# Attention on one core: the products of the probabilities with the values go to the end of each slot of TensorE's order

## The chip, the core and the metric

The kernel runs on one NeuronCore of a Trainium2 chip. Five engines work at once, each through its own list of instructions in the written order: TensorE (PE; its weight loads are shown apart as PEld), VectorE (DVE), ScalarE (ACT), GpSimd (POOL) and SyncE (SP), which here issues most transfers. An instruction starts when those ahead of it on its engine and the semaphores that it waits for allow it. The metric is the device time of one execution in microseconds (us).

## The reference

For x of 8 batches with 512 rows of 512 columns, each row is normalised to xn. Then s = attention(xn) (16 heads of 32 columns, softmax over all 512 rows), g = silu(mixture of experts(xn)), and the result is x + s * g. Attention in short:

```
q, k, v = split(xn @ Wqkv.T + b)
attn    = softmax(q @ k.T / sqrt(32))      per head, 512 x 512
s       = (attn @ v) @ out_w.T + out_b
```

## The kernel before, in words

Three phases follow one another: tokens (normalisation, router, shared expert), experts, and attention. The change is in the last one, `attention_phase`.

Attention works on 32 groups g (8 batches b with 4 groups j of 4 heads). A group has eight slots s = 0 to 7, two for each head: `pair` 0 (even s) and `pair` 1 (odd s), each with half of the keys. So there are 256 slots; each engine's list has one `step` a group and in it a loop over s. In a slot TensorE issues:

- **sc** (`scores`, L1579): two matmuls that make the scores of this slot into the one tile `sc`. They wait until the exponential of the slot before has read it.
- **pv** (`weigh_values`, L1590): four matmuls of the probabilities made two slots earlier (high parts `p_hi`, low parts `p_lo`) with the values.
- **mx** (`scores_for_max`, L1568): two matmuls of scores of the next group into the one tile `mx`, of which VectorE takes the row maxima (`neg_max`, L1394). They wait until the maxima of the slot before have been read out.
- in slot 1 a transpose of maxima (`turn_maxima`, "max1", L1557), which needs its bank `aux[0]` back from the x0 product of slot 0;
- **aux**: a half product x0 to x3 in slots 0, 1, 2 and 7 (twelve matmuls of 256 columns, L1550 or L1603), or half of the q or k product in slots 3 to 6 (six of 512 columns, L1540);
- in slot 5, at the end, the other transpose ("max0").

The way of one slot's probabilities: ScalarE takes the exponential (`probs`, L1279); `p_hi` is a rounded copy, by VectorE in even slots (L1401) and by ScalarE in odd ones (L1285); GpSimd subtracts it to make `p_lo` (L1509). There are two buffers of each, one per pair, so the copy of slot s overwrites the one of slot s-2, which pv reads in slot s. Both copies wait for that:

```python
dve.wait_ge(exp_done, 2 * unit + pair + 1)
dve.wait_ge(pv_done, 2 * unit + pair - 1)
dve.tensor_copy(p_hi[pair][:], probs[pair][:]).then_inc(phi_done[pair], 1)
```

VectorE's list of a slot is: outputs of the half product of the slot before (L1424 and L1428, or L1387), in some slots `normalise` (L1413), `qk_low` (L1377) and `ctx_low_part` (L1417); then in even slots `p_hi`; then `maxima` (L1394); then in even slots `ctx_sum` of a finished head (L1407); in slot 1 `max_low` (L1382), which gives `aux[0]` back and for which ScalarE must have made `neg_hi` (L1267).

ScalarE's list of a slot is: small copies, the exponential, in even slots two reads of `pv` (L1292, L1295), in odd slots `p_hi`, in slot 1 `neg_hi`. Once a batch, after slot 5 of group j = 0, comes `open_gate`: a table load, a silu over the batch's gate tile and another table load (L1318, L1319).

Nothing is planned at run time: the order is the one written out in `step`.

Of the kernel before, what the change touches and what calls it, by code (L numbers as in the profile page):

```python
# [20 lines left out]
GH = P // HD  # L21
G = H // GH
# [999 lines left out]
def attention_phase(nc, consts, w_hi, w_lo, xT_hi, xT_lo, qk_bias, v_bias, o_bias, xT, x, acc_rows, out):  # L1022
# [10 lines left out]
    with ExitStack() as ctx:  # L1033
# [80 lines left out]
        def product(j, n):  # L1114

            nth = 4 * j + n - 3
            if j == 0 and n < 3:
                return "v", 0, 1, n + 1
            if 0 <= nth < 2 * TT:
                return "out", -1, nth % 2, nth // 2  # L1120
            if j == 3 and n == 3:
                return "v", 1, 1, 0
            return "v", 1, 0, nth - 2 * TT

        def has(b, j, use):
            if not isinstance(b, int):
                return use[0] != "t"
            g = G * b + j
            if use[0] == "x":
                return 0 <= b + product(j, int(use[1]))[1] < B  # L1130
            if use[0] == "t":
                return g == G * B - 1
            return g + {"max1": 0, "max0": 1, "q": 2, "k": 2}[use] < G * B

        def earlier(b, j, use, bank=None):

            if not isinstance(b, int):
                per = 32 if bank is None else 16
                return per * b + (earlier(3, j, use, bank) - 3 * per)
            names = list(BANK)  # L1140
            count = sum(bank in (None, at) for at in PROLOGUE)
            for step in range(G * b + j + 1):
                for name in names if step < G * b + j else names[:names.index(use)]:
                    count += has(step // G, step % G, name) and bank in (None, BANK[name])
            return count
# [5 lines left out]
        def turn(b, j, use):  # L1151

            return earlier(b, j, use, BANK[use])
# [378 lines left out]
        def _(pe):  # L1532
            def turned_product(a, c, bank, free, part=None):

                if part != 1:
                    pe.wait_ge(aux_read[bank], free)
                cols = slice(a * D + c * P, a * D + (c + 1) * P)
                for k in range(KT) if part is None else range(2 * part, 2 * part + 2):
                    for q, (w, xt) in enumerate(((w_hi, xT_hi), (w_lo, xT_hi), (w_hi, xT_lo))):
                        last = pe.matmul(aux[bank][:], w[:, k, cols], xt[:, k, :],  # L1540
                                         start=(k == 0 and q == 0), stop=(k == KT - 1 and q == 2))
                if part != 0:
                    last.then_inc(aux_done, 1)

            def v_product(half, s, bank, free):
                pe.wait_ge(aux_read[bank], free)
                cols = slice(2 * D + half * W2, 2 * D + (half + 1) * W2)
                for k in range(KT):
                    for q, (xt, w) in enumerate(((xT_hi, w_hi), (xT_lo, w_hi), (xT_hi, w_lo))):
                        last = pe.matmul(aux[bank][:, 0:W2], xt[:, k, s * P:(s + 1) * P], w[:, k, cols],  # L1550
                                         start=(k == 0 and q == 0), stop=(k == KT - 1 and q == 2))
                last.then_inc(aux_done, 1)
# [7 lines left out]
            def scores_for_max(g, g2, h, tp):  # L1560
                if h % 2 == 0 and tp == 0:
                    pe.wait_ge(stacked[h // 2], 16 * 6 * (g + 1))
                index = 2 * GH * g + 2 * h + tp
                if not isinstance(index, int) or index > 0:
                    pe.wait_ge(mx_read, index)
                for n in range(2):
                    at = slice((2 * tp + n) * P, (2 * tp + n + 1) * P)
                    last = pe.matmul(mx[:, n, :], stack[0][g2][0:K3, h, at], stack[1][g2][0:K3, h, :],  # L1568
                                     start=True, stop=True)
                last.then_inc(mx_done, 1)  # L1570

            def scores(unit, g, g2, h, pair):
                if pair == 0 and h % 2 == 0:
                    pe.wait_ge(neg_stacked[h // 2], 32 * (g + 1))
                if not isinstance(unit, int) or unit > 0 or pair > 0:
                    pe.wait_ge(exp_done, 2 * unit + pair)
                for n in range(2):
                    at = slice((2 * pair + n) * P, (2 * pair + n + 1) * P)
                    last = pe.matmul(sc[:, n, :], stack[1][g2][:, h, at], stack[0][g2][:, h, :],  # L1579
                                     start=True, stop=True)  # L1580
                last.then_inc(sc_done, 1)

            def weigh_values(unit, c, h, pair):
                pe.wait_ge(plo_done, 2 * unit + pair + 1)
                if pair == 0 and (not isinstance(unit, int) or unit > 1):
                    pe.wait_ge(ctx_added, unit - 1)
                first = 2 * (h % 2)
                for n in range(2):
                    for q, part in enumerate((p_hi, p_lo)):
                        last = pe.matmul(pv[h % 2][0:VW, :], v_cols[c // 2][:, 2 * pair + n, (c % 2) * 2 + h // 2, first:first + 3, :]  # L1590
                                         .rearrange("p b d -> p (b d)"),
                                         part[pair][:, n, :], start=(pair == 0 and n == 0 and q == 0),
                                         stop=(pair == 1 and n == 1 and q == 1))
                last.then_inc(pv_done, 1)

            def out_product(b, half, tt, bank, free):
                pe.wait_ge(aux_read[bank], free)
                if tt == 0 and half == 0:
                    pe.wait_ge(clo_done, G * (b + 1))
                cols = slice(3 * D + half * W2, 3 * D + (half + 1) * W2)  # L1600
                for k in range(KT):
                    for q, (cp, w) in enumerate(((ctx_hi, w_hi), (ctx_lo, w_hi), (ctx_hi, w_lo))):
                        last = pe.matmul(aux[bank][:, 0:W2], cp[:, k, tt * P:(tt + 1) * P], w[:, k, cols],  # L1603
                                         start=(k == 0 and q == 0), stop=(k == KT - 1 and q == 2))
                last.then_inc(aux_done, 1)
# [14 lines left out]
            def step(b, j):  # L1620
                g = G * b + j
                first = isinstance(b, int) and g == 0

                def half_product(n):
                    use = f"x{n}"
                    if not has(b, j, use):
                        return
                    kind, ahead, half, at = product(j, n)
                    if kind == "v":
                        v_product(half, at, BANK[use], turn(b, j, use))  # L1630
                    else:
                        out_product(b + ahead, half, at, BANK[use], turn(b, j, use))

                for s in range(2 * GH):
                    h, pair = divmod(s, 2)
                    unit = GH * g + h
                    scores(unit, g, j % 2, h, pair)
                    if h > 0 or not first:
                        weigh_values(unit - 1, j if h > 0 else (j - 1) % G, (h - 1) % GH, pair)
                    if s == 0:  # L1640
                        scores_for_max(g, j % 2, GH - 1, 1)
                    elif follows(b, j, 1):
                        scores_for_max(g + 1, (j + 1) % 2, (s - 1) // 2, (s + 1) % 2)
                    if s == 1:
                        turn_maxima(g, 1, BANK["max1"], turn(b, j, "max1"))
                    if s in SLOT_OF_X:
                        half_product(SLOT_OF_X[s])
                    for a, use in enumerate("qk"):
                        if s in (2 * a + 3, 2 * a + 4) and has(b, j, use):
                            if s == 3 and j == 2:  # L1650
                                pe.wait_ge(x_turned, 32 * (b + 1))
                            turned_product(a, (j + 2) % G, BANK[use], turn(b, j, use), s - 2 * a - 3)
                    if s == 5 and has(b, j, "max0"):
                        turn_maxima(g + 1, 0, BANK["max0"], turn(b, j, "max0"))

# [99 lines left out]
```

## Time and profile before

| what | us |
|---|---|
| median of 3 runs | 1737.67 (1736.32 to 1739.3) |
| the profiled execution, its own time | 1739.06 |
| its span in the profile | 1737.2 |
| TensorE busy in the span | 1493.7 (86%) |
| GpSimd, VectorE, ScalarE busy | 1104.0, 1180.4, 1034.0 |

Outside the span lie 1739.06 - 1737.2 = 1.9 us. The attention phase is the second half of the span: its first sc starts at 819.8 us, its last pv ends about 1710 us. Matmuls overlap: one of 512 columns is shown with 0.40 us, while the next starts 0.23 us after it. So TensorE's pace is read from starts, and its busy share only tells where it was never without work.

### The profile page before, as it was taken

How to read it: one execution, taken by the hardware profiler on the slowest of the kernel's cores; microseconds unless marked ns; L12 is line 12 of the kernel's file. 1: busy time of each engine (PE TensorE's matmuls, PEld its weight loads, DVE VectorE, ACT ScalarE, POOL GpSimd, SP SyncE). 2: the span in 40 equal slices, each digit the busy share in tenths (PEclk: the TensorE clock that was granted, in tenths of full speed). 3: DMA queues.
4: the chain of work that ended last, by engine and by line, in shares of the span. 5: the costliest groups of instructions: out<-in, count | busy, mean ns of one | idle time of the engine just before them, and what ended most of it. 6: DMA issues, size and time to landing. Idle time of an engine off the chain costs nothing.

```text
span 1737.2 us, 25018 instructions
## 1 busy us (share of the span) xinstructions
PE 1493.7 (86%) x7584; PEld 1192.2 (69%) x7584; DVE 1180.4 (68%) x1868; ACT 1034.0 (60%) x1449; POOL 1104.0 (64%) x692
## 2 busy tenths in 40 slices
PE   3988998882887888846999999999999999999986
PEld 2767777762776767735767777777777877777754
DVE  5566666661667666523777887877878778788783
ACT  2333333332666666621778687786787877877773
POOL 2344444445687787740766877866768767687784
PEclk9999999996999899877999999999999999999997
DMA  6244444446877777853353552534534526245241
GB/s 239 75 149 153 153 152 150 149 155 206 257 207 213 217 213 206 254 146 63 57 132 64 126 130 48 147 87 92 138 65 106 124 58 172 53 118 133 44 134 54
DMA packets 113486, 236.20 MB, mean 136 GB/s; under 512 B 30960, under 2 KB 31984, under 8 KB 108064
## 3 DMA queue, kind: packets, MB, share of 16 engines
q1 hardware_dynamic: 98848, 213.87, 43.1%
q0 software_dynamic: 14592, 21.76, 5.5%
q8 instruction: 24, 0.39, 0.1%
q14 instruction: 22, 0.18, 0.0%
HBM read 123.12 MB, written 61.64 MB: 106 GB/s over the span
## 4 chain that ended last, share of the span: by engine, by line
PE 40%; DVE 6%; issue 4%; ACT 3%; DMA 1%; POOL 1%; SPq 0%; DVEq 0%; POOLq 0%; ACTq 0%
PE pv L1590 10%; PE aux L1540 9%; PE mx L1568 6%; PE sc L1579 5%; PE aux L1550 5%; PE aux L1603 4%; DVE neg_max L1394 2%; DVE p_hi L1401 2%; ACT probs L1279 1%; ACT gate L1318 1%; DVE norm L1413 1%; POOL p_lo L1509 1%; DVE ctx_sum L1407 1%; PE aux L1557 1%; ACT L1319 1%
## 5 line engine op out<-in xcount | busy, mean ns | idle before, releaser
L1509 POOL TENSOR_TENSOR p_lo<-probs,p_hi 128x1024 fp32r<-128x1024 f32 x256 | 620.1, 2424 | 264.1 <-DVE p_hi L1401 162.0
L1279 ACT ACTIVATE probs<-sc 128x1024 f32<-128x1024 f32 x256 | 261.7, 1022 | 110.8 <-PE sc L1579 105.9
L1394 DVE TENSOR_REDUCE neg_max<-mx 128x2 f32<-128x1024 f32 x256 | 311.0, 1215 | 21.8 <-PE mx L1568 19.8
L1590 PE MATMUL pv<-p_hi,v_cols 128*96 128x512 f32 x512 | 206.0, 402 | 7.1 <-POOL p_lo L1509 7.0
L966 PE MATMUL gup<-xt,gu_hi 128*128 128x320 f32 x512 | 160.9, 389 | 56.7 <-POOL gu_lo L800 53.2
L1590 PE MATMUL pv<-p_lo,v_cols 128*96 128x512 f32 x512 | 204.6, 400 | 0.0
L1568 PE MATMUL mx<-k_stack,q_stack 96*128 96x512 f32 x512 | 169.7, 414 | 27.9 <-DVE neg_max L1394 22.5
L1401 DVE CAST p_hi<-probs 128x1024 fp32r<-128x1024 f32 x128 | 122.4, 956 | 95.0 <-ACT probs L1279 85.9
L1579 PE MATMUL sc<-q_stack,k_stack 98*128 98x512 f32 x512 | 167.1, 408 | 19.1 <-ACT probs L1279 16.2
L966 PEld LDWEIGHTS gup<-xt,gu_hi 128*128 128x128 f32 x512 | 112.1, 219 | 68.7 <-issue 64.5
L288 POOL DMA_INDIRECT slot_table<-entry,slot_no x128 | 126.2, 986 | 43.6 <-issue 43.6
L1568 PEld LDWEIGHTS mx<-k_stack,q_stack 96*128 96x128 f32 x512 | 95.9, 195 | 70.8 <-DVE neg_max L1394 34.4
L1285 ACT ACTIVATE p_hi<-probs 128x1024 fp32r<-128x1024 f32 x128 | 135.8, 1061 | 5.8 <-PE pv L1590 1.6
L968 PE MATMUL gup<-xt,gu_lo 128*128 128x160 f32 x512 | 129.0, 252 | 0.0
L1540 PE MATMUL aux<-xT_hi,w_hi 128*128 128x512 f32 x256 | 103.9, 406 | 22.3 <-PEq L641 21.2
L822 POOL DMA_INDIRECT acc_rows<-ys,ids_s x64 | 103.3, 1615 | 22.2 <-issue 20.6
L572 PE MATMUL gu<-xT_hi,sw_hi 128*128 128x512 f32 x256 | 106.8, 417 | 9.2 <-DVE lg_sum L519 9.2
L1590 PEld LDWEIGHTS pv<-p_hi,v_cols 128*96 128x96 f32 x512 | 83.4, 163 | 43.9 <-POOL p_lo L1509 15.2
L1579 PEld LDWEIGHTS sc<-q_stack,k_stack 98*128 98x128 f32 x512 | 85.1, 192 | 40.3 <-ACT probs L1279 21.0
L968 PEld LDWEIGHTS gup<-xt,gu_lo 128*128 128x128 f32 x512 | 110.7, 216 | 0.2
L1590 PEld LDWEIGHTS pv<-p_lo,v_cols 128*96 128x96 f32 x512 | 84.5, 165 | 35.4
L284 POOL TENSOR_TENSOR carrier<-zero_rows 128x1 f32<-128x1 f32 x8 | 1.5, 193 | 161.3 <-DVE slot_no L514 161.3
(184 smaller groups left out, 3827.2 us busy)
## 6 DMA issues: line engine op xcount, KB each, us to landing
raw_gu<-in_W_gate_dram SPq DMA_DIRECT2D x32, 512.0 KB, 3.4
raw_gu<-in_W_up_dram SPq DMA_DIRECT2D x32, 512.0 KB, 4.9
raw_dn<-in_W_down_dram SPq DMA_DIRECT2D x32, 512.0 KB, 7.6
q_stack<-q_hi SPq DMA_DIRECT2D x128, 128.0 KB, 3.4
k_stack<-k_hi SPq DMA_DIRECT2D x128, 128.0 KB, 3.6
xin<-in_x_dram SPq DMA_DIRECT2D x10, 1024.0 KB, 8.7
xT_hi<-xT SPq DMA_DIRECT2D x9, 1024.0 KB, 5.0
xT_lo<-xT SPq DMA_DIRECT2D x9, 1024.0 KB, 8.7
```

The lines of the kernel that those rows point to most:

```text
L288: pool.indirect_dma_start(out=table, out_offset=bass.IndirectOffsetOnAxis(ap=slot_no[:, j:j + 1], axis=0), in_=entry[:, t, k, :], in_offse ...
L966: pe.matmul(gup[it][:, j, 0:C2], gu_hi[c][:, j, k, at], xt[c][:, k].rearrange("p a s -> p (a s)"), start=(k == 0), stop=False, skip_group_ ...
L968: last = pe.matmul(gup[it][:, j, 0:CAP], gu_lo[c][:, j, k, at], xt[c][:, k, 0], start=False, stop=(k == KT - 1), skip_group_check=True)
L1279: act.activation(probs[pair][:], sc[:], ACT.Exp, scale=SCALE).then_inc(exp_done, 1)
L1285: act.activation(p_hi[pair][:], probs[pair][:], ACT.Copy).then_inc(phi_done[pair], 1)
L1394: dve.tensor_reduce(neg_max[h // 2][:, h % 2, 2 * tp:2 * tp + 2], mx[:], AX.X, ALU.max, negate=True).then_inc(mx_read, 1)
L1401: dve.tensor_copy(p_hi[pair][:], probs[pair][:]).then_inc(phi_done[pair], 1)
L1509: pool.tensor_tensor(p_lo[pair][:], probs[pair][:], p_hi[pair][:].bitcast(F32), ALU.subtract).then_inc(plo_done, 1)
L1540: last = pe.matmul(aux[bank][:], w[:, k, cols], xt[:, k, :], start=(k == 0 and q == 0), stop=(k == KT - 1 and q == 2))
L1568: last = pe.matmul(mx[:, n, :], stack[0][g2][0:K3, h, at], stack[1][g2][0:K3, h, :], start=True, stop=True)
L1579: last = pe.matmul(sc[:, n, :], stack[1][g2][:, h, at], stack[0][g2][:, h, :], start=True, stop=True)
L1590: last = pe.matmul(pv[h % 2][0:VW, :], v_cols[c // 2][:, 2 * pair + n, (c % 2) * 2 + h // 2, first:first + 3, :] .rearrange("p b d -> p (b ...
```

## The change

In the loop over slots the call of `weigh_values` moves down, behind the mx matmuls, the max1 transpose and the half products or q/k halves. Only the max0 transpose of slot 5 stays behind it. No instruction, wait, buffer or transfer is added or taken away, and no other engine's list is touched.

```diff
                     scores(unit, g, j % 2, h, pair)
-                    if h > 0 or not first:
-                        weigh_values(unit - 1, j if h > 0 else (j - 1) % G, (h - 1) % GH, pair)
                     if s == 0:
                         scores_for_max(g, j % 2, GH - 1, 1)
                     elif follows(b, j, 1):
...
                             turned_product(a, (j + 2) % G, BANK[use], turn(b, j, use), s - 2 * a - 3)
+                    if h > 0 or not first:
+                        weigh_values(unit - 1, j if h > 0 else (j - 1) % G, (h - 1) % GH, pair)
                     if s == 5 and has(b, j, "max0"):
                         turn_maxima(g + 1, 0, BANK["max0"], turn(b, j, "max0"))
```

## Rows read from the trace of the kernel before

**Rows 1.** Page, busy time of an engine: us, share, instructions.
```profile
PE 1493.7 (86%) x7584; PEld 1192.2 (69%) x7584; DVE 1180.4 (68%) x1868; ACT 1034.0 (60%) x1449; POOL 1104.0 (64%) x692
```
**Rows 2.** Attention's window: PE, PEld, DVE, ACT, POOL busy (count); granted clock, DMA, GB/s.
```profile
819.80:1710.00 890.20, 842.82 (x4199) 657.98 (x4197) 701.28 (x861) 687.58 (x905) 661.49 (x284) 0.98 0.43 101
```
**Rows 3.** Chain that ended last, in attention: start us, us to the next piece, what.
```profile
1158.63 0.47 PE sc L1579 x2
1159.11 0.92 PE pv L1590 x4
1160.02 0.46 PE mx L1568 x2
...
1176.83 2.56 PE aux L1603 x12
...
1181.25 1.43 PE aux L1603 x12
```
**Rows 4.** Timeline of TensorE, sc of two slots eight apart: start us, us.
```profile
1244.40 0.63 PE L1579 MATMUL sc<-q_stack,k_stack 98*128 98x512 f32 x2
...
1271.00 0.63 PE L1579 MATMUL sc<-q_stack,k_stack 98*128 98x512 f32 x2
```
**Rows 5.** Timeline of TensorE, long waits: start, us, [idle before and its releaser].
```profile
1062.09 0.73 PE L1579 MATMUL sc<-q_stack,k_stack 98*128 98x512 f32 x2 [2.03 <-ACT probs L1279]
...
1196.38 1.22 PE L1568 MATMUL mx<-k_stack,q_stack 96*128 96x512 f32 x2 [2.14 <-DVE neg_max L1394]
...
1624.68 0.73 PE L1579 MATMUL sc<-q_stack,k_stack 98*128 98x512 f32 x2 [2.03 <-ACT probs L1279]
```
**Rows 6.** Who waited for whom in attention: us in total, times, longest.
```profile
PE mx L1568 <- DVE neg_max L1394: 22.5, 24, 2.1
```
**Rows 7.** Timelines of TensorE and VectorE: a copy that waited for pv, and another.
```profile
852.27 0.39 PE L1590 MATMUL pv<-p_lo,v_cols 128*96 128x512 f32 x1
852.77 1.57 DVE L1401 CAST p_hi<-probs 128x1024 fp32r<-128x1024 f32 x1 [0.35 <-PE pv L1590]
854.26 1.21 DVE L1394 TENSOR_REDUCE neg_max<-mx 128x2 f32<-128x1024 f32 x1
855.53 0.73 PE L1568 MATMUL mx<-k_stack,q_stack 96*128 96x512 f32 x2 [0.52 <-DVE neg_max L1394]
...
1253.42 0.68 DVE L1401 CAST p_hi<-probs 128x1024 fp32r<-128x1024 f32 x1
```
**Rows 8.** Groups by line, the low parts: busy us, mean ns, idle before.
```profile
L1509 POOL TENSOR_TENSOR p_lo<-probs,p_hi 128x1024 fp32r<-128x1024 f32 x256 | 620.1, 2424 | 264.1 <-DVE p_hi L1401 162.0 <-ACT p_hi L1285 101.8
```
**Rows 9.** Timelines of VectorE, ScalarE and TensorE around slot 1 of a group.
```profile
1297.64 0.68 DVE L1407 TENSOR_TENSOR ctx_sum<-pv,ctx_low 32x512 f32<-32x512 f32 x1
1298.25 0.41 DVE L1424 TENSOR_TENSOR aux<-aux,o_bias 128x256 f32<-128x256 f32 x1
1298.50 1.06 ACT L1285 ACTIVATE p_hi<-probs 128x1024 fp32r<-128x1024 f32 x1
1298.70 0.42 DVE L1428 TENSOR_TENSOR gate<-aux,gate 128x256 f32<-128x256 f32 x1
...
1299.25 0.27 PE L1557 MATMUL aux<-ident,neg_max 128*8 128x128 f32 x1 [0.45 <-DVE gate L1428]
...
1299.56 0.27 ACT L1267 ACTIVATE neg_hi<-aux 8x128 fp32r<-8x128 f32 x1
...
1300.17 0.27 DVE L1382 TENSOR_TENSOR neg_lo<-aux,neg_hi 8x128 fp32r<-8x128 f32 x1
```
**Rows 10.** Timeline of VectorE, the low part of the context in slot 4.
```profile
1251.11 2.39 DVE L1417 SCALAR_TENSOR_TENSOR ctx_lo<-norm,v_bias,ctx_hi 128x512 fp32r<-128x512 f32 x1
```
**Rows 11.** Timeline of ScalarE around the gate of a batch.
```profile
1283.82 1.28 ACT L1318 ACT_TABLE_LOAD   x1
...
1288.51 1.00 ACT L1279 ACTIVATE probs<-sc 128x1024 f32<-128x1024 f32 x1
```
**Rows 12.** Window of 4 us after a long wait, columns as in Rows 2.
```profile
1176.00:1180.00 4.00, 4.00 (x18) 3.62 (x18) 2.79 (x5) 1.65 (x3) 3.26 (x2) 0.59 0.37 77
```

## Prediction

> **What bounds the kernel now.** I read the page's busy times first [rows 1]: TensorE leads with 86%, and no other engine passes 68%. Shares over the whole span mix three phases, so next comes the window of the attention phase alone [rows 2]: there TensorE is shown busy for 842.8 of 890.2 us at a granted clock of 0.98, with the other four engines at 657 to 702 us. The chain of waits then says what a slot is made of [rows 3]: sc 0.47, pv 0.92, mx 0.46, aux 1.43 us, one behind the other, in all 3.28 us. The reader is to see that hardly anything else stands in this chain: TensorE sets the pace. From sc to sc over eight slots without a wait is 1271.00 - 1244.40 = 26.60 us [rows 4]. This is a group at its best. The real one is longer: between two waits at the same place of a batch, five batches apart, lie 1624.68 - 1062.09 = 562.59 us [rows 5], 28.13 us for each of 20 groups. So the kernel loses only 1.5 us a group to waits, and every new wait of TensorE in a slot is paid in full, since no engine beside it sets a longer pace.
>
> Which wait ends last decides about this change. TensorE's waits for the maxima sum to 22.5 us, in 24 of 256 slots [rows 6]. That is little because the loop has room: in the old order pv stands between sc and mx, so the maxima of the slot before have 0.92 us more.
>
> **The change part by part.** No instruction goes or comes, so TensorE's own work stays 26.6 us a group. The half products finish 0.92 us earlier in their slot, and their readers on ScalarE and VectorE were not what TensorE waited for: nothing gained. What counts is who waits for pv, which now ends at the end of its slot. Let E be the moment at which the last matmul of a slot has been streamed and the sc of the next one can start.
>
> *The copy of the probabilities.* In slot s the copy to `p_hi` overwrites what pv reads in the same slot s. Today pv is done 1.5 us after the slot's start, about when the exponential ends, so the wait costs nothing. After the change it ends at E + 0.16: a last pv starts at 852.27, its successor's turn is 0.23 later, it ends at 852.66; the waiting copy starts at 852.77 [rows 7]. So the copy starts at E + 0.27, instead of about 1.8 us after the slot's start.
>
> *Even slots, on VectorE.* Behind the copy in VectorE's list stands this slot's reading of the maxima, and the next slot's mx waits for that. In the new order mx is due right behind sc, at E + 0.47. The copy takes 0.68 us undisturbed and took 1.57 in the row where it waited for pv [rows 7]; such long ones lie under a running `p_lo`. The `p_lo` of the odd slot before takes 2.42 us [rows 8] and will end near E + 0.5, so only some 0.2 us lie under it: I take 0.78. The maxima start 0.08 before the copy's shown end and take 1.21, and mx follows 0.06 later [rows 7]. Together 0.27 + 0.78 - 0.08 + 1.21 + 0.06 = 2.24; less 0.47 this is a wait of **1.77 us in every odd slot**, 7.1 us a group. Bounds: 1.67 with the copy at 0.68, 2.56 with it at 1.57. It can't be hidden by working ahead: the loop pv, copy, maxima, mx, aux, pv runs through TensorE's own order.
>
> *Odd slots, on ScalarE.* There the copy delays the next exponential, not the maxima. It ends at E + 0.27 + 1.06 = 1.33 [rows 9], the exponential of the next slot then about E + 2.4, and the following sc is due at E + 3.3: covered, with 0.9 us to spare. It isn't covered at three places.
>
> *Slot 1, before the transpose.* The max1 transpose needs `aux[0]`, which VectorE gives back when it has put out x0. In VectorE's list this comes behind the delayed maxima of slot 0 (end E + 2.18) and ctx_sum (0.68), and takes 0.87 (1298.25 to 1299.12); TensorE follows 0.13 later [rows 9]: E + 3.9. It is due behind mx at 2.24 + 0.46 = 2.70. Wait 1.2 us a group. Below, 0.45 as today in that row; above, 1.7, where two outputs are queued.
>
> *Slot 2, before x2.* It needs `aux[0]` back from the transpose. ScalarE makes `neg_hi` behind its copy, so with E as the end of slot 1: 1.33 + 0.27, then 0.27 for `neg_lo` on VectorE [rows 9] and 0.15 of handing over: E + 2.0. x2 is due at 0.47 + 0.46 = 0.93: 1.1 us a group. Below 0.5, if the two small steps overlap; above 1.4, with the 0.34 us that VectorE let pass before `neg_lo` in the row.
>
> *Slot 4, the context's low part,* in three groups of four. It stands ahead of VectorE's copy and needs ScalarE's high part, which comes behind the delayed copy of slot 3, at about E + 2.1. It takes 2.39 us under a running `p_lo` [rows 10], so ends at 4.5, and the copy of slot 4 is due at 3.29 + 0.27 = 3.56: 0.9 us in three of four, 0.7 a group; below nothing, if the short duration of the others applies.
>
> *The gate, once a batch.* Now it costs TensorE 2.03 us [rows 5]. From the first table load to the end of the exponential of slot 6 ScalarE needs 1289.51 - 1283.82 = 5.7 us [rows 11]. It starts behind the copy of slot 5, at E + 1.33; so that exponential ends at E + 7.0, where sc of slot 7 is due at E + 3.3: 3.7 us a batch, 0.9 a group. Below 0.5, as today.
>
> *Transfers.* The maxima's two, issued by SyncE behind `neg_lo`, leave later, but their reader is the sc of slot 4, two slots longer than before: hidden. The queue gets nothing new.
>
> Sum: 7.1 + 1.2 + 1.1 + 0.7 + 0.9 = 11.0 us of waits, a group of 37.6 us, against 28.13: +9.5. The last group has no mx to wait for, so 31 groups count: +294 us. From the profiled execution's own 1739.1 this is 2033 us. (Its time is 1.4 us above the median of the runs shown, less than they differ among themselves.)
>
> *The clock.* The waits also reach TensorE's speed. Behind a wait of 2.14 us mx took 1.22 us where others take 0.7 [rows 5], and in a window of 4 us behind another wait the granted clock was 0.59 [rows 12], so some 3.3 us of it ran at 1.2 instead of 2.4 GHz; twelve aux matmuls took 2.56 instead of 1.43 us [rows 3]. Between the first and the last of the rows there are eight waits of 2.0 to 2.15 us, and behind five of them the clock fell [rows 5]; a fall costs up to half of 3.3 = 1.65 us. In the new order slot 1 has 1.77 and 1.2 us of waiting close together, where I expect a fall nearly each time; slots 3, 5 and 7 have somewhat under 2 us, where I take one of three. Two falls a group at 1.3 us (a part of the slow time lies in waits, where it costs nothing) are 2.6 us, 81 us in all: **2114 us**. No fall gives 2033; one in each of four pairs at 1.65 gives 6.6 a group and 2238.
>
> The Trainium skill bears on this, in "TensorE: Matmul & The Clock Gate", section "A second HAM failure mode: psum-queue depth-cycling": an engine that pauses briefly but often between groups of matmuls swings between its two clock levels, and pays again and again for warming up. By that rule each pair would have its fall, and the time would be the 2238 above; this trace agrees for five of eight such waits.
>
> **The rivals.** (a) *The clock stays up*: 2033 us. For it: three of the eight waits had no fall, and the usual new wait is 1.77, shorter than all of them. (b) *It falls in every pair*: 2238 us. For it: five of eight; against it, the 6.5 us of work between two waits. (c) *Smaller waits*, each at its lower bound: 4 x 1.67 + 0.45 + 0.5 + 0 + 0.5 = 8.1, +6.6 a group, 1944 us. Against it: several would have to come together. (d) *Faster*: mx starts earlier after sc, its maxima are read earlier, and today's 22.5 us of waits for them [rows 6] go: 1717 us. It decides if the copies of even slots don't come later than now, that is if pv ended within some 1.8 us of the slot's start; it will end after 3.4. Nothing in the list allows that with two buffers. (e) *No change*, 1739: if the maxima were read ahead of the copy on VectorE; in its list they stand behind it.
>
> **How the numbers follow.** The forecast with some falls (2075 to 2180) has 0.5, (a) with its surroundings (1975 to 2075) 0.24, (b) 0.15, (c) 0.06, (d) 0.03, (e) 0.02. The range reaches down to include (a) and up to (b): 1975 to 2240, leaving out (c), (d), (e) and a part above (b). A change of 0.2% (3.5 us) is about what a measurement of this kernel can tell from none; beyond it slower has 0.95, faster 0.03, within it 0.02.
>
> **What would show it.** In the profile after: VectorE's copies wait for pv, not for the exponential; TensorE's mx waits for the maxima about 1.7 us in nearly each odd slot, some 220 us in all; the transpose waits for an output; x2 waits for `neg_lo`; attention's window is some 375 us longer at a clock below 0.95; tokens and experts stay as they are. It would be wrong if mx waited much less, or in even slots as well, which would mean that the maxima of odd slots come late too; or if the clock's share were another.

## The result, and the profile after

The changed kernel takes 2121.45 us (median of 4 runs, 2113.01 to 2140.46), the kernel before 1738.49 (median of 4, 1736.32 to 1740.76): ratio 1.2218, 95% interval 1.2132 to 1.2303. It is slower by 383 us; 2114 had been forecast.

The profiled execution of the changed kernel is the slowest of its four runs: 2140.46 us, span 2138.6, granted clock 0.884 where the others had 0.891 to 0.899. Its busy times and clock by slices:

```profile
PE 1652.6 (77%) x7584; PEld 1283.1 (60%) x7584; DVE 1172.2 (55%) x1868; ACT 1013.9 (47%) x1449; POOL 1096.2 (51%) x692
...
PEclk9999999789999978888888898888889899888887
```

Against [rows 1] VectorE, ScalarE and GpSimd do the work of before in as many instructions; TensorE is busy 159 us longer with the same instructions, so it ran slower, and it still stood idle more. Tokens and experts, the first 15 slices, are as long as before: attention's first sc starts at the same 820 us. The attention window, to be held against [rows 2]:

```profile
819.80:2110.00 1290.20, 999.65 (x4196) 749.00 (x4195) 690.27 (x861) 664.99 (x904) 648.95 (x284) 0.87 0.30 70
```

It is 400 us longer, at a clock of 0.87 instead of 0.98. (From the first sc to the start of the last pv it is 403: 1292.9 instead of 890.0.) Who waited for whom in attention (us in total, times, longest), where before stood [rows 6]:

```profile
PE mx L1568 <- DVE neg_max L1394: 223.8, 130, 3.3
PE sc L1579 <- ACT probs L1279: 26.0, 9, 3.6
PE aux L1557 <- DVE gate L1428: 11.7, 14, 0.9
PE aux L1603 <- DVE neg_lo L1382: 10.7, 14, 1.0
PE aux L1550 <- DVE neg_lo L1382: 10.0, 14, 0.8
PE aux L1557 <- DVE v_cols L1387: 7.6, 13, 0.8
...
DVE p_hi L1401 <- PE pv L1590: 247.9, 95, 5.4
DVE p_hi L1401 <- ACT probs L1279: 6.2, 9, 0.7
...
POOL p_lo L1509 <- ACT p_hi L1285: 510.5, 125, 6.2
```

Most of the new idle time of TensorE stands in the first row: mx waits for the maxima about 130 times, in attention nearly always in an odd slot. The two rows of VectorE show that its copy now waits for pv; in the kernel before it waited for the exponential, as its group there says (busy, mean ns, idle before):

```profile
L1401 DVE CAST p_hi<-probs 128x1024 fp32r<-128x1024 f32 x128 | 122.4, 956 | 95.0 <-ACT probs L1279 85.9 <-PE pv L1590 9.0
```

The last row will matter as well: GpSimd waits 510.5 us for ScalarE's copies of the odd slots, where it was 101.8 before. One chain of the even slots, from the timelines of GpSimd, TensorE and VectorE at slots 0 and 1 of a group:

```profile
1512.70 2.39 POOL L1509 TENSOR_TENSOR p_lo<-probs,p_hi 128x1024 fp32r<-128x1024 f32 x1 [5.03 <-ACT p_hi L1285]
...
1514.33 0.39 PE L1590 MATMUL pv<-p_lo,v_cols 128*96 128x512 f32 x1
1514.57 0.63 PE L1579 MATMUL sc<-q_stack,k_stack 98*128 98x512 f32 x2
1514.77 0.87 DVE L1401 CAST p_hi<-probs 128x1024 fp32r<-128x1024 f32 x1 [3.64 <-PE pv L1590]
1515.56 1.21 DVE L1394 TENSOR_REDUCE neg_max<-mx 128x2 f32<-128x1024 f32 x1
1516.82 0.73 PE L1568 MATMUL mx<-k_stack,q_stack 96*128 96x512 f32 x2 [1.63 <-DVE neg_max L1394]
1518.41 0.37 PE L1557 MATMUL aux<-ident,neg_max 128*8 128x128 f32 x1 [0.85 <-DVE gate L1428]
```

The slot before ends, and sc starts, at E = 1514.57. The copy starts at E + 0.20, mx at E + 2.25: forecast were 0.27 and 2.24.

To split the 400 us, I took TensorE's starts in attention from the timeline. What lies between two starts beyond the undisturbed spacing goes to "waits" if a wait is shown there, and otherwise to "clock and hiccups"; so the two add up to the whole by construction. The forecast adds its terms to a group at its best, 26.60 us, for 31 groups, and so stands beside the column after: 11.0 x 31 and 2.6 x 31. What it took off for the kernel before is (28.13 - 26.60) x 31 = 47.

| attention, us | before | after | more | forecast, after |
|---|---|---|---|---|
| waits | 54.7 | 331.4 | 277 | 341 |
| clock and hiccups | 21.7 | 145.0 | 123 | 81 |

The execution split here was 19 us longer than the median of its runs; if that is clock, as its lower grant suggests, the median's additional clock share is some 104 us, and 277 + 104 = 381 is near the measured 383.

### The profile page after: what moved, and what is told of

It reads as the page before. It is cut to its first block, busy times and chain, and to the rows that moved or that the text cites. A ratio compares the mean times of both kernels' runs of the same rounds, so it can differ in the third digit from the quotient of the medians.

```text
span 2138.6 us, 25018 instructions
## 1 busy us (share of the span) xinstructions
PE 1652.6 (77%) x7584; PEld 1283.1 (60%) x7584; DVE 1172.2 (55%) x1868; ACT 1013.9 (47%) x1449; POOL 1096.2 (51%) x692
## 4 chain that ended last, share of the span: by engine, by line
PE 39%; DVE 12%; issue 7%; ACT 4%; DVEq 0%; DMA 0%; SPq 0%; POOL 0%; ACTq 0%; POOLq 0%
PE pv L1590 11%; PE aux L1540 8%; DVE neg_max L1394 7%; PE aux L1603 6%; PE mx L1568 6%; PE aux L1550 5%; PE sc L1579 3%; DVE p_hi L1401 2%; ACT probs L1279 1%; DVE ctx_sum L1407 1%; ACT ctx_hi L1303 1%; PE aux L1557 1%; ACT gate L1318 1%; ACT L1319 0%; ACT L1318 0%
## 5 line engine op out<-in xcount | busy, mean ns | idle before, releaser
L1509 POOL TENSOR_TENSOR p_lo<-probs,p_hi 128x1024 fp32r<-128x1024 f32 x256 | 609.6, 2382 | 678.1 <-ACT p_hi L1285 510.5
L1568 PE MATMUL mx<-k_stack,q_stack 96*128 96x512 f32 x512 | 190.6, 456 | 228.9 <-DVE neg_max L1394 223.8
L1590 PE MATMUL pv<-p_hi,v_cols 128*96 128x512 f32 x512 | 228.4, 446 | 4.7 <-POOL p_lo L1509 4.7
L1590 PE MATMUL pv<-p_lo,v_cols 128*96 128x512 f32 x512 | 222.8, 435 | 0.0
L1579 PE MATMUL sc<-q_stack,k_stack 98*128 98x512 f32 x512 | 176.5, 428 | 26.1 <-ACT probs L1279 26.0
L1382 DVE TENSOR_TENSOR neg_lo<-aux,neg_hi 8x128 fp32r<-8x128 f32 x64 | 17.8, 278 | 263.4 <-ACT neg_hi L1267 263.4
L1579 PEld LDWEIGHTS sc<-q_stack,k_stack 98*128 98x128 f32 x512 | 100.5, 205 | 64.6 <-ACT probs L1279 32.0
L1590 PEld LDWEIGHTS pv<-p_hi,v_cols 128*96 128x96 f32 x512 | 98.8, 193 | 38.4 <-POOL p_lo L1509 7.9
L1590 PEld LDWEIGHTS pv<-p_lo,v_cols 128*96 128x96 f32 x512 | 96.2, 188 | 34.4 <-issue 2.4
L1540 PE MATMUL aux<-xT_lo,w_hi 128*128 128x512 f32 x256 | 115.0, 449 | 0.0
```

Of the source, the lines that this page charges most:

```text
L1509: pool.tensor_tensor(p_lo[pair][:], probs[pair][:], p_hi[pair][:].bitcast(F32), ALU.subtract).then_inc(plo_done, 1)
L1540: last = pe.matmul(aux[bank][:], w[:, k, cols], xt[:, k, :], start=(k == 0 and q == 0), stop=(k == KT - 1 and q == 2))
```

## The experiments

**Theories.** T, the forecast's: the even slots' late pv holds VectorE's copy, the copy holds the maxima, the maxima hold mx. R, a rival: the odd slots' late pv delays ScalarE's copy, and through it something that T calls covered. A second question is how much of the loss is clock. All idle times of mx below are from the window 790 to 2100 us (all_late_reduce: to 2190), as in the row above.

**maxima_first: the maxima ahead of the copy on VectorE**

```diff
-                    if pair == 0:
-                        high_probs(unit, 0)
                     if s == 0:
                         maxima(g, GH - 1, 1)
                     elif follows(b, j, 1):
                         maxima(g + 1, (s - 1) // 2, (s + 1) % 2)
+                    if pair == 0:
+                        high_probs(unit, 0)
```

> The changed kernel, but in VectorE's list of an even slot the reading of the maxima stands ahead of the copy to p_hi; pv stays at the end of the slot and the copies stay as late as they are. Theory (the loss is the maxima queued behind the late copy): mx no longer waits in odd slots; what stays is 1.8 us before the max1 transpose, 1.1 before x2, 0.75 in slot 4, the gate; about 1860 us (1820 to 1910), mx waits under 60 us in all instead of 224. Rival (the late copy itself, through p_lo and the buffers, sets the pace): 2121 us as now, within 20.

Measured: 1883.87 us (1881.49 to 1886.25), ratio 1.0839 [1.0784, 1.0894]. mx waits 65.1 us in 48 slots (under 60 us expected) instead of 223.8 in 130. So copy ahead of maxima carries some 240 of the 383 us. But this edit takes the maxima from behind the copy whatever holds the copy up, so it doesn't tell T from R.

**late_even_slots and late_odd_slots: half of the change each**

```diff
+                    if (h > 0 or not first) and pair == 1:
+                        weigh_values(...)
...
-                    if h > 0 or not first:
+                    if (h > 0 or not first) and pair == 0:
                         weigh_values(...)
```

This is late_even_slots: pv last in even slots alone. late_odd_slots has 0 and 1 exchanged.

> pv at the end in even slots only; odd slots in the old order. Theory: in the odd slot mx then stands behind pv and is due 0.93 us later, while the maxima are as late as in the changed kernel, so its wait is 1.77 - 0.93 = 0.85 us instead of 1.77; with 1.2 us before the transpose and nothing at x2 and the gate about 1870 us (1830 to 1910). Rival (each moved pv costs the same, whatever slot it is in): half the loss, about 1930 us.

> pv at the end in odd slots only; even slots in the old order. VectorE's copies are then not late, ScalarE's are. Theory: mx has little wait (under 60 us in all) but where the context's low part stands ahead of VectorE's copy in slot 4, since its high part is behind ScalarE's late copy (about 2 us in three groups of four); about 1 us before the transpose, the gate at 3.7; about 1840 us (1790 to 1890), less than with the even slots alone. Rival (each moved pv costs the same): about 1930 us.

Measured: even alone 1901.48 us (1899.53 to 1903.42), ratio 1.0941 [1.0888, 1.0993]; odd alone 2108.2 (2105.4 to 2111.0), ratio 1.2142 [1.2092, 1.2192]. The first held. The second did not, by 268 us: the odd slots alone, which the forecast had called covered, cost nearly as much as the whole change. And the two together cost 383, not 165 + 374 = 539: their delays overlap.

In both, mx waits, but behind different copies. Its waits and VectorE's copies as a group (busy, mean ns, idle before), first of late_even_slots:

```profile
PE mx L1568 <- DVE neg_max L1394: 126.8, 168, 4.1
...
L1401 DVE CAST p_hi<-probs 128x1024 fp32r<-128x1024 f32 x128 | 90.6, 708 | 315.5 <-PE pv L1590 309.9 <-ACT probs L1279 5.6
```

and of late_odd_slots:

```profile
PE mx L1568 <- DVE neg_max L1394: 212.7, 128, 3.6
...
L1401 DVE CAST p_hi<-probs 128x1024 fp32r<-128x1024 f32 x128 | 207.8, 1623 | 117.9 <-ACT probs L1279 111.6 <-PE pv L1590 6.2
```

With even slots late, the copy waits long for pv and is then short, as T says. With odd slots late it hardly waits for pv at all, but is shown with 1.62 us instead of 0.71. The timelines of late_odd_slots, in order of time, say why:

```profile
1324.77 1.06 ACT L1285 ACTIVATE p_hi<-probs 128x1024 fp32r<-128x1024 f32 x1 [4.73 <-PE pv L1590]
1325.90 2.40 POOL L1509 TENSOR_TENSOR p_lo<-probs,p_hi 128x1024 fp32r<-128x1024 f32 x1 [5.47 <-ACT p_hi L1285]
1326.86 1.99 DVE L1401 CAST p_hi<-probs 128x1024 fp32r<-128x1024 f32 x1 [2.96 <-ACT probs L1279]
1328.77 1.21 DVE L1394 TENSOR_REDUCE neg_max<-mx 128x2 f32<-128x1024 f32 x1
1330.04 0.73 PE L1568 MATMUL mx<-k_stack,q_stack 96*128 96x512 f32 x2 [1.54 <-DVE neg_max L1394]
```

ScalarE's copy is late, so GpSimd's `p_lo` of the odd slot runs until 1328.30. VectorE's copy of the even slot is released in the middle of that, at 1326.86, and ends 0.55 us after `p_lo`: it moves on only when GpSimd is done. This is a standstill and no slower running: of the 128 copies 96 start under a `p_lo` that has 0.99 to 1.53 us left, and every one of them ends 0.54 to 0.57 us after that `p_lo`, whatever was left. The maxima stand behind it. With the 0.68 us of an undisturbed copy [rows 7] mx could have started 1.31 us earlier, and 0.23 of its wait would be left. (The exponential too is late: it releases the copy at 2.39 us after the sc at 1324.47.) This is R, and its way: ScalarE's copy, GpSimd's `p_lo`, VectorE's copy, maxima, mx.

**copy_two_buffers: even slots no longer wait for the pv of their own slot**

```diff
-                if not isinstance(unit, int) or unit > 0:
-                    dve.wait_ge(pv_done, 2 * unit + pair - 1)
-                dve.tensor_copy(p_hi[pair][:], probs[pair][:]).then_inc(phi_done[pair], 1)
+                if not isinstance(unit, int) or unit > 1:
+                    dve.wait_ge(pv_done, 2 * unit + pair - 3)
+                dve.tensor_copy(p_hi[pair][h % 2][:], probs[pair][:]).then_inc(phi_done[pair], 1)
```

The old wait goes to GpSimd, ahead of `p_lo`; to find room, `neg_hi` and `neg_lo` share a tile.

> The changed kernel with a second p_hi buffer for even slots, so VectorE's copy no longer waits for the pv of its own slot; GpSimd's p_lo waits for it instead. Theory (the wait comes from overwriting what pv reads): the copies start behind the exponential again, mx's waits in odd slots shrink to some 2 us where the context's low part is in front and to nothing elsewhere; about 1880 us (1820 to 1940). Rival (p_lo late is as bad as the copy late): above 2050 us.

Measured: 2068.39 us (2064.47 to 2072.31), ratio 1.1901 [1.1829, 1.1973]. T's expectation is refuted, and the time is that of its rival. The copy's group and mx's waits:

```profile
L1402 DVE CAST p_hi<-probs 128x1024 fp32r<-128x1024 f32 x128 | 208.4, 1628 | 111.3 <-ACT probs L1280 110.7 <-PE pv L1594 0.6
```

```profile
PE mx L1572 <- DVE neg_max L1395: 194.1, 144, 2.6
```

The wait for pv is gone (0.6 us), and in its place stands the longer copy, 1.63 us as in late_odd_slots: in the changed kernel the wait for pv hid the standstill under `p_lo`. The chain shown for it has both: pv lets the copy start at 1514.77, but the odd slot's `p_lo` runs until 1515.09, and the copy ends 0.55 us after that. So the second way alone keeps 330 of the 383 us.

**The same copy without the standstill.** If the copy stands still because of GpSimd, another instruction that does the same may not. A maximum over groups of one element is a copy as well:

```diff
-                dve.tensor_copy(p_hi[pair][:], probs[pair][:]).then_inc(phi_done[pair], 1)
+                dve.tensor_reduce(p_hi[pair][:], probs[pair][:].rearrange("p n (s o) -> p n s o", o=1), AX.X, ALU.max
+                                  ).then_inc(phi_done[pair], 1)
```

It was put into four kernels: the old order (old_order_reduce), the whole change (all_late_reduce), late_odd_slots and copy_two_buffers.

> The kernel before with VectorE's copy by the reduce, as a control. Copies of 1.2 us instead of 0.96 on average, none held up by p_lo; the old order has room for them: 1737 to 1765 us. If it comes out below 1730 the hold-ups cost the old order something too.

> The kernel with pv late in odd slots only, where VectorE's copy to p_hi is made by a tensor_reduce over groups of one element (the same values; some 1.2 us by the 1.21 of the maxima, instead of 0.68 for a free copy). Theory: in odd slots the late thing is GpSimd's p_lo, and VectorE's copy, which starts under it, stands still till p_lo ends; a reduce does not stand still, so the copies take 1.2 instead of 1.62 on average and none takes 2; mx waits shrink from 205 to some 60 us; about 1890 us (1830 to 1950) instead of 2108. Rival (ScalarE's late chain acts by another way, not through VectorE's copy): 2070 us or more.

> All pv late, a second p_hi buffer for even slots, and VectorE's copy by the reduce: both suspected ways are cut, that over pv (the buffer) and that over the running p_lo (the reduce). Theory of two ways, each of which is enough: mx waits under 80 us, about 1920 us (1850 to 1980), though the buffer alone gave 2068. Rival (a third way): 2050 us or more.

> The changed kernel with VectorE's copy by the reduce, one buffer. Theory: the copy still waits for pv, so nothing is gained and its 1.2 us instead of 0.78 go onto each wait of mx: 0.42 x 4 x 31 = 52 us more, about 2180 us (2130 to 2240). Rival (the running p_lo alone makes the copy late): below 2000 us.

| kernel | us, with the copy | us, with the reduction | ratio to before [95%] |
|---|---|---|---|
| old order | 1738.5 | 1742.74 | 1.0029 [1.0009, 1.0049] |
| late_odd_slots | 2108.2 | 1975.02 | 1.1371 [1.1330, 1.1412] |
| copy_two_buffers | 2068.4 | 1973.03 | 1.1360 [1.1309, 1.1410] |
| the whole change | 2121.5 | 2215.74 | 1.2757 [1.2711, 1.2803] |

The sign turns as a standstill under GpSimd would have it: the reduction wins 133 and 95 us where copies lay under `p_lo`, and loses 94 where they waited for pv and were short. In that last kernel, the whole change, the copies can't stand still any more, but they still wait for pv, and mx waits 267.5 us:

```profile
L1401 DVE TENSOR_REDUCE p_hi<-probs 128x1024 fp32r<-128x1024 f32 x128 | 155.9, 1218 | 259.2 <-PE pv L1591 249.8 <-ACT probs L1279 9.3
```

So the way over pv alone is enough too. Timelines of copy_two_buffers_reduce, a slot with the odd `p_lo` and, further on, a slot 4:

```profile
1317.29 2.39 POOL L1513 TENSOR_TENSOR p_lo<-probs,p_hi 128x1024 fp32r<-128x1024 f32 x1 [4.11 <-ACT p_hi L1286]
1318.40 1.22 DVE L1402 TENSOR_REDUCE p_hi<-probs 128x1024 fp32r<-128x1024 f32 x1
...
1325.64 2.38 DVE L1419 SCALAR_TENSOR_TENSOR ctx_lo<-norm,v_bias,ctx_hi 128x512 fp32r<-128x512 f32 x1 [0.67 <-ACT ctx_hi L1304]
...
1330.34 0.73 PE L1573 MATMUL mx<-k_stack,q_stack 96*128 96x512 f32 x2 [1.79 <-DVE neg_max L1395]
```

The reduction runs its 1.22 us right under `p_lo`, and over all 128 its mean is 1.22. The expected sizes were partly missed. late_odd_slots_reduce came out above its range (1830 to 1950), though below its rival's 2070, copy_two_buffers_reduce at the upper end of its own, and the whole change lost 94 us where 52 were expected. mx still waits 140.0 us in 124 slots in copy_two_buffers_reduce (under 80 expected) and 170.3 in 130 in late_odd_slots_reduce (some 60). What shows there is that the reduction is itself 0.54 longer than a free copy and starts behind ScalarE's late exponential, and that in slot 4 the context's low part still takes 2.38 us under `p_lo`.

**aux_before_mx and pv_behind_mx: how far back pv may go.** The first puts mx behind the half product or q/k half in slots 3, 5 and 7, with pv last. The second has the order sc, mx, pv, then transpose and aux:

```diff
                         scores_for_max(g + 1, (j + 1) % 2, (s - 1) // 2, (s + 1) % 2)
+                    if h > 0 or not first:
+                        weigh_values(unit - 1, j if h > 0 else (j - 1) % G, (h - 1) % GH, pair)
                     if s == 1:
```

> The changed kernel with mx behind the aux product in slots 3, 5 and 7 (sc, aux, mx, pv); pv stays at the end. Theory: 1.4 us of TensorE's own work goes ahead of the waiting mx, so its wait there falls from 1.77 to about 0.4 us, three times a group: 4.2 us x 31 = 130 us less, and some 60 us less for the clock; about 1930 us (1890 to 1980). Rival (the end of the slot moves with pv, so nothing is won): 2121 us.

> pv behind mx only, still ahead of the transpose and the half products (sc, mx, pv, aux). Theory: pv ends 2.0 us after the slot's start, the copy starts at 2.13 instead of about 1.8, the maxima are out at 4.1 and mx of the odd slot is due at 3.75: 0.35 us a pair; about 1757 us (1735 to 1790). Rival (moving pv behind mx is already the harm, since mx has lost 0.93 us of room): above 1850 us.

Measured: aux_before_mx 1966.7 us (1966.45 to 1966.95), ratio 1.1327 [1.1283, 1.1371]: the time is as expected, but mx still waits 124.9 us, 99 less than in the changed kernel where 130 less were expected. pv_behind_mx 1821.28 (1820.05 to 1823.2), ratio 1.0487 [1.0456, 1.0519], between what the theory and the rival gave. Its pv stands only one mx (0.46 us) later than before, and yet mx waits 73.2 us in 112 slots: 51 us more than [rows 6]. From the first sc to the last pv it is 85 us longer; the other 34 us stand in no shown wait. By TensorE's starts most of them lie around mx: where no wait is shown, mx starts 0.54 us behind sc and pv 0.56 behind mx at the median, where in the kernel before the steps behind sc and mx took 0.47 and 0.46.

**neg_hi_first: x2's wait.** ScalarE makes `neg_hi` ahead of its late copy in slot 1.

```diff
-                    if pair == 1:
-                        high_probs(unit, 1)
                     if s == 1:
                         max_high(1, BANK["max1"], made(b, j, "max1"), g)
+                    if pair == 1:
+                        high_probs(unit, 1)
```

> The changed kernel with ScalarE's neg_hi of slot 1 ahead of its late copy. Theory: x2 of slot 2 no longer waits for neg_lo, 25 us in issue terms in the trace after, and the clock stays up a little oftener; 2085 us (2065 to 2105) beside some 2121 of the changed kernel. Rival (the wait is taken over by the mx of slot 3): 2121 us.

Measured: 2129.79 us (2124.93 to 2141.67), ratio 1.2257 [1.2216, 1.2298]: no gain, and the theory's 2085 is refuted. x2 no longer waits (20.7 us gone), but mx waits 227.6 us instead of 223.8, and attention's clock is 0.85. Taking out one wait gave nothing back; why the clock took so much of it isn't settled.

**fill_waits: the clock.** In slots 1, 3, 5 and 7 TensorE makes six redundant products of 512 columns (in a helper, `filler`) into the bank that the next product overwrites anyway, just ahead of mx, so that it is at work while the maxima are late:

```diff
+                    use = {1: "x1", 3: "q", 5: "k", 7: "x3"}.get(s)
+                    if use and has(b, j, use) and (j, s) != (0, 1):
+                        filler(BANK[use], turn(b, j, use))
                     if s == 0:
                         scores_for_max(g, j % 2, GH - 1, 1)
```

> The changed kernel, with six extra matmuls of 512 columns (1.4 us) in front of the waiting mx of nearly each odd slot; they write the bank that the next product starts anew, so nothing but TensorE's idleness changes. If the clock's falls cost the 123 us that the trace after shows beside the waits: the granted clock of attention goes from 0.87 to above 0.96 and the time falls to 2000 to 2050 us, with less work done per time and 1.4 us more of it in each pair. Rival (the slow clock lies in the waits and costs nothing): 2121 us, within 20, and a higher clock.

Measured: 2045.97 us (2045.68 to 2046.26), ratio 1.1772 [1.1724, 1.1821]. Its attention window, and mx's waits for the maxima:

```profile
819.80:2010.00 1190.20, 1044.80 (x4840) 791.78 (x4840) 691.25 (x860) 660.75 (x901) 647.63 (x282) 0.96 0.32 75
```

```profile
PE mx L1568 <- DVE neg_max L1394: 78.4, 105, 3.7
```

The trace holds 4840 - 4196 = 644 extra matmuls, at 0.23 us from start to start 148 us. They went into the waits, which fell by 223.8 - 78.4 = 145 us. So the extra work cost nothing, the maxima came no earlier, and the kernel gained 75 us, with the granted clock up from 0.87 to 0.96. The time is as expected, the clock just short of the expected "above 0.96". With nothing else changed the 75 us are put down to the clock; they are probably less than its whole price, since 0.96 is not yet 0.98.

None of these kernels beats the one before.

## Why the prediction came near, and where it was wrong

*TensorE sets the pace, and a new wait is paid in full.* Nothing speaks against it: the 400 us are found as waits and slow stretches of TensorE. (The four engines that the prediction sets beside it are three: the 658 us are TensorE's own weight loads.)

*Even slots, 1.77 us a wait, 7.1 a group.* The size held: copy and mx started at E + 0.20 and E + 2.25, which is 1.78 us behind where mx was due. The rows of waits show somewhat less, 1.63 for this one, as they count from the shown end of sc; so 223.8 us over 31 groups, 7.2 in some four waits a group, are to be held against 7.1 + 0.7 with slot 4's term. late_even_slots shows that pv alone can do it.

*"Odd slots, on ScalarE ... covered, with 0.9 us to spare."* This is the step that failed. It followed the late copy to the next exponential and sc, but neither to the copy on VectorE that this exponential releases nor to the `p_lo` that ScalarE's copy releases. That `p_lo` ends near E + 3.8 (in late_odd_slots 1328.30, where sc started at 1324.47), and the next slot's copy stands still until then. The forecast had the `p_lo` in its sum, with an overlap of 0.2 us, because by then the copy was waiting for pv anyway. So the total came out, by luck in so far as the way left out ended at the same moment as the one that was counted, while the statement on the cause, that the loop through pv and the even copy makes the loss, is only half of it: with that loop cut the kernel is still 1.19 times as long as before (copy_two_buffers), and with the odd slots alone 1.21.

*The rule of the lock.* The Trainium skill, "SBUF — State Buffer", section "Who interferes with whom", says that a copy or cast on VectorE can need the port pair that it shares with GpSimd; whichever starts first holds it to its end, the other stands fully still, and a reduction on trn2 never contends. The runs agree: copies of 2.0 us that end 0.55 us after `p_lo` (a free one takes 0.68, so some 0.13 us of it isn't held back), reductions of 1.22 us under the same `p_lo`.

*Transpose, 1.2 us a group, and x2, 1.1.* Right in place, somewhat large: counted from start to start they took 27.4 and 25.4 us, 0.9 and 0.8 a group.

*Slot 4, the context's low part, 0.7.* It lies within mx's waits. Those after slot 4 mostly are 2.26 to 2.39 us in groups j = 0 and 3, 3.16 to 3.28 in j = 2, and 1.51 to 1.63 in j = 1, which has no such part in slot 4. So it costs about 0.7 us twice and 1.6 once in four groups: 0.7 a group as forecast, but not as 0.9 three times. In seven of the eight groups j = 2 the copy behind the low part falls under another product of GpSimd and stands still once more, until 0.55 to 0.56 us after its end:

```profile
1576.05 1.73 POOL L1515 TENSOR_TENSOR gate<-gate,x_in 128x512 f32<-128x512 f32 x1
1576.59 1.75 DVE L1401 CAST p_hi<-probs 128x1024 fp32r<-128x1024 f32 x1
```

*The gate, 3.7 us a batch.* Held: sc waits with 3.55 to 3.60 us, as in this row of TensorE's timeline, which answers to those of 2.03 in [rows 5].

```profile
1504.47 1.22 PE L1579 MATMUL sc<-q_stack,k_stack 98*128 98x512 f32 x2 [3.60 <-ACT probs L1279]
...
1506.41 1.22 PE L1568 MATMUL mx<-k_stack,q_stack 96*128 96x512 f32 x2 [0.73 <-DVE neg_max L1394]
```

*The clock, 81 us.* Here a size was off: 145 in the profiled execution, some 126 at the median. The sum came nearer than that because two other terms missed the other way: waits of 341 us against 331, and 47 us taken off for the kernel before against 76. That these offset each other is luck. In the rows just shown sc and mx take 1.22 us behind the wait instead of 0.73. The Trainium skill, "TensorE: Matmul & The Clock Gate", section "A second HAM failure mode: psum-queue depth-cycling", as the prediction read it, would have given a fall in each pair and 205 us (2238). The runs lie between that and the 81.

*Rivals.* (a), 2033, would need the clock to stay up; fill_waits at 0.96 and 2046 is near it. (c), (d) and (e) did not come. (e) named the maxima ahead of the copy, which is maxima_first; even that stays 147 us above the kernel before: there mx still waits 65.1 us, the transpose 38.4, x2 21.1 and sc for the gate 27.3.

**What stays open:** what decides in which slot the clock falls; why the steps around mx are longer in pv_behind_mx, some 34 us outside its shown waits; how much of the 235 us that copy_two_buffers_reduce still loses is the longer reduction and how much the late exponential; and whether a kernel with both second buffers would keep the late pv for nothing, which wasn't run.

## What to carry to other kernels

Moving work that reads a buffer to the end of its slot moves the moment at which that buffer's writer may run; follow that writer to every engine it releases, and not only to the next step of the chain in hand. An operation shown with a longer duration may be waiting: hold the long ones of a group against what the neighbouring engine does in that stretch. When one cause is found, remove it alone and see what is left: here two delays ended at the same moment, and each hid the other.

## What was not expected of the hardware

A copy on VectorE that starts under GpSimd's `p_lo` doesn't show its standstill as idle time but as its own duration: 1.99 us instead of 0.68, ending 0.55 us after `p_lo`. The same copy as a reduction takes 1.22 us, under `p_lo` or not; in the old order that made the kernel 0.29% slower. And filling TensorE's waits with redundant products gave 75 us back, with no wait but those filled and the granted clock to show for it.
